# Layer 0's score matrix from its upper blocks, the lower ones by transposition, in a two-layer graph attention kernel

**Trace summary.** The page is one execution under the profiler, slowest core; times in us unless marked ns, Lnnn a source line. Parts: engine busy times, 40 slices in busy tenths (PEclk is TensorE's granted clock), DMA queues, the critical chain, the costliest instruction groups (busy, mean ns, idle before and its releaser), DMA issues.

```text
span 2111.5 us, 27625 instructions
## 1 busy us (share of the span) xinstructions
PE 1991.5 (94%) x9613; PEld 1200.0 (57%) x9613; DVE 1756.2 (83%) x3346; ACT 989.7 (47%) x1265; POOL 389.5 (18%) x290
## 2 busy tenths in 40 slices
PE   3879999999999999999999999999999999999984
PEld 3765555656555655655665555566555556665521
DVE  2558889797988979898897988979798897979785
ACT  1665454454546445454545445454554544545310
POOL 2110212212022221202222120222202121120101
PEclk9989999999999999999999999999999999999987
DMA  4211112021210302111030211202121120200000
GB/s 115 70 50 51 31 41 80 21 84 35 63 41 22 99 22 80 31 60 51 21 101 20 70 32 53 68 21 90 32 65 36 41 80 21 90 1 21 1 20 21
DMA packets 168788, 102.89 MB, mean 49 GB/s; under 512 B 4799, under 2 KB 168642, under 8 KB 168642
## 3 DMA queue, kind: packets, MB, share of 16 engines
q1 hardware_dynamic: 168576, 100.94, 15.8%
q10 hardware_dynamic: 66, 0.01, 0.0%
HBM read 84.17 MB, written 16.78 MB: 48 GB/s over the span
## 4 chain that ended last, share of the span: by engine, by line
DVE 48%; PE 30%; issue 14%; ACT 2%; DMA 2%; POOL 2%; DVEq 1%; SPq 0%; POOLq 0%; ACTq 0%
DVE f_qs L1155 21%; PE f_e_ps L721 11%; PE f_n_ps L813 8%; PE f_n_ps L776 4%; DVE f_ahT_pT_lo L1092 3%; DVE f_xs L1099 2%; DVE f_ahT_pT_hi L1092 2%; PE f_e_ps L727 2%; DVE f_stats L1052 2%; DVE f_hT_hs_lo L1060 2%; DMA f_adj<-in_adj 2%; DVE f_xb L1219 1%; PE f_e_ps L766 1%; DVE f_y L1172 1%; DVE f_y L1168 1%
## 5 line engine op out<-in xcount | busy, mean ns | idle before, releaser
L813 PE MATMUL f_n_ps<-f_qs,f_hb 128*65 128x512 f32 x2048 | 932.3, 595 | 12.1 <-DVE f_qs L1155 7.0
L1155 DVE SCALAR_TENSOR_TENSOR f_qs<-f_ub,f_V,f_mT 128x1024 f32<-128x1024 f32 x512 | 668.5, 1324 | 10.6 <-PE f_n_ps L813 8.3
L813 PEld LDWEIGHTS f_n_ps<-f_qs,f_hb 128*65 128x65 f32 x2048 | 267.6, 138 | 478.2 <-issue 434.0
L921 ACT ACTIVATE f_T<-f_e_ps 128x1024 f32<-128x1024 f32 x128 | 131.0, 1024 | 280.0 <-PE f_e_ps L727 280.0
L1067 DVE CUSTOM_DVE_ANT_0 f_T<-f_e_ps,f_T 128x1024 f32<-128x1024 f32 x128 | 156.2, 1220 | 114.1 <-issue 61.8
L721 PE MATMUL f_e_ps<-f_hT_hs_hi,f_ahT_pT_hi 128*128 128x512 f32 x512 | 236.3, 461 | 4.8 <-DVE f_ahT_pT_lo L1061 4.8
L721 PE MATMUL f_e_ps<-f_hT_hs_lo,f_ahT_pT_hi 128*128 128x512 f32 x512 | 201.8, 394 | 0.0
L721 PE MATMUL f_e_ps<-f_hT_hs_hi,f_ahT_pT_lo 128*128 128x512 f32 x512 | 201.7, 394 | 0.0
L1356 POOL TENSOR_TENSOR f_hrstd<-f_hvar,half 128x32 f32<-128x32 f32 x16 | 118.4, 7402 | 438.8 <-DVE f_hvar L1190 438.8
L1365 POOL TENSOR_SCALAR f_off<-f_adj 128x1024 bf16<-128x1024 uint32 x120 | 152.2, 1268 | 192.1 <-DMA f_adj<-in_adj 151.3
L1352 POOL TENSOR_TENSOR f_idle_p<-one 128x1 f32<-128x1 f32 x96 | 38.1, 397 | 782.7 <-DMA f_adj<-in_adj 782.7
(11 more groups left out here) (142 smaller groups left out, 2630.6 us busy)
## 6 DMA issues: line engine op xcount, KB each, us to landing
f_adj<-in_adj SPq DMA_DIRECT2D x120, 512.0 KB, 3.8
f_xs<-in_x SPq DMA_DIRECT2D x16, 1024.0 KB, 5.6
out<-f_y SPq DMA_DIRECT2D x16, 1024.0 KB, 4.5
f_qs<-in_adj SPq DMA_DIRECT2D x8, 512.0 KB, 6.0
wa<-in_L_gnn_W SPq DMA_DIRECT2D x4, 64.0 KB, 2.2
aT<-in_L_gnn_a SPq DMA_DIRECT2D x4, 1.0 KB, 2.2
attn_rows<-in_L_gnn_a_src ACTq DMA_DIRECT2D x1, 5.0 KB
attn_rows<-in_L_gnn_a_dst ACTq DMA_DIRECT2D x1, 5.0 KB
```

Source lines behind the costliest of these rows:

```text
L813: last = pe.matmul(n_ps[0:E + 1, half_, :], hb[:, j, h, :], qs[u % Q_RING][:, half_ * 512:(half_ + 1) * 512], start=(j == 0), stop=(j == R ...
L921: act.activation(T[:, r, :], flat(e_ps[r % 2][:]), ACT.Relu, scale=4.0).then_inc(S["pos_ready"], 1)
L1155: dve.scalar_tensor_tensor(qs[u % Q_RING][:], ub[h], V[:, j, h:h + 1], mT[p][:, j, :], ALU.max, ALU.mult)\
```

**Starting point.**

| | before |
|---|---|
| median of 3 runs | 2117.01 us (2115.05 to 2118.24) |
| the profiled execution | 2113.62 us, span 2111.5 us |
| TensorE (PE) busy | 1991.5 us, 94% |
| TensorE weight loads (PEld) busy | 1200.0 us, 57% |
| VectorE (DVE) busy | 1756.2 us, 83% |
| ScalarE (ACT) busy | 989.7 us, 47% |
| GpSimd (POOL) busy | 389.5 us, 18% |
| chain that ended last | DVE 48%, PE 30%, issue 14%, ACT 2% |
| mean granted TensorE clock | 0.985 of full speed |

**Task.**

```python
# layer 0, for each of the 16 graphs
h = relu(layernorm(x))
e = leaky_relu(einsum('bid,bjd->bij', h * a_0[:, 0], h), 0.2)   # e is symmetric in i and j
scores = where(adj == 1, e, -9e15)
x = x + softmax(scores, -1) @ h
# layer 1: 4 heads of 64 columns
h = relu(layernorm(x))
hw = einsum('bnd,hde->bhne', h, W)
w = leaky_relu(e_src[..., :, None] + e_dst[..., None, :], 0.01)  # from hw, a_src and a_dst
att = softmax(where(adj == 0, -1e9, w), -1)
out = layernorm(relu(att @ hw + bias) + hw) * gamma + beta
x = x + out
```

**Patch.**

`scores` computes for tile r only the columns from 128r on. Since the unmasked scores are symmetric, the blocks left of the diagonal are transposes of blocks of earlier tiles: the new `keep_raw` on ScalarE copies the unmasked columns right of the diagonal of tile r into the places of `T` where the later tiles find them, and `scores` of a later tile turns them by TensorE into its PSUM tile. The mask is added afterwards, in the new `mask_scores`. The projection of layer 1 is made in three pieces (rows 0 to 3, 4 and 5, 6 and 7) with tiles 0, 1 and 2; `turn_ends`, `spread_tops`, `turn_u` and `spread_u` come two tiles later than before, and no unit is left in the first part on TensorE (`EARLY` = 0). ScalarE's and VectorE's lists are reordered. Two semaphores (`s_ready`, `raw_ready`) are added to the list.

```diff
--- before.py
+++ after.py
@@ -48,7 +48,7 @@
 SUM_PRODUCTS = ((0, 0), (0, 1), (1, 0))
 
 SUM_AT = [8 + 2 * i for i in range(R)]
-EARLY = 4
+EARLY = 0
 HEAD_AT = [9, 17, 26]
 TURN_AT = 24
 TURN1_AT = 31
...
@@ -714,18 +714,31 @@
                     need(pe, S["h1T_ready"], g * C)
                 if r >= 2:
                     need(pe, S["t_ready"], n - 1)
-                for half_ in range(2):
-                    cols = slice(half_ * 512, (half_ + 1) * 512)
+                for half_ in range(r // 4, 2):
+                    first = max(r * P, half_ * 512)
+                    cols = slice(first, (half_ + 1) * 512)
                     for c in range(C):
                         for i, (a, b) in enumerate(PRODUCTS):
-                            pe.matmul(e[:, half_, :], ahT[a][:, c, r * P:(r + 1) * P], hT[b][:, c, cols],
-                                      start=(c == 0 and i == 0), stop=False)
-                    if half_ == 0:
-                        need(pe, S["off_ready"], n + 1)
-
-                    for kk in range(4):
-                        last = pe.matmul(e[:, half_, kk * P:(kk + 1) * P], off[:, half_ * 4 + kk, r * P:(r + 1) * P], identb[:],
-                                         start=False, stop=(kk == 3))
+                            last = pe.matmul(e[:, half_, first - half_ * 512:512], ahT[a][:, c, r * P:(r + 1) * P], hT[b][:, c, cols],
+                                             start=(c == 0 and i == 0), stop=False, skip_group_check=True)
+                if r > 0:
+                    need(pe, S["raw_ready"], g * (R - 1) + r)
+                for q in range(r):
+                    last = pe.matmul(e[:, q // 4, (q % 4) * P:(q % 4 + 1) * P], T[:, r, q * P:(q + 1) * P], ident[:], is_transpose=True,
+                              start=(q == 0 and r >= 4), stop=False, skip_group_check=True)
+                last.then_inc(S["s_ready"], 1)
+
+            def mask_scores(g, r):
+
+                n = g * R + r
+                e = e_ps[r % 2]
+                if r < R - 1:
+                    need(pe, S["raw_ready"], g * (R - 1) + r + 1)
+                need(pe, S["off_ready"], n + 1)
+
+                for kk in range(R):
+                    last = pe.matmul(e[:, kk // 4, (kk % 4) * P:(kk % 4 + 1) * P], off[:, kk, r * P:(r + 1) * P], identb[:],
+                                     start=False, stop=(kk % 4 == 3), skip_group_check=True)
                 last.then_inc(S["e_ready"], 1)
 
             def turn_low(g):
...
@@ -766,10 +779,11 @@
                     last = pe.transpose(h1T_in[:, r // 4, (r % 4) * P:(r % 4 + 1) * P], h1[:, r, c * P:(c + 1) * P], ident[:])
                 last.then_inc(S["h1T_psum"], 1)
 
-            def project(g):
-                need(pe, S["h1T_ready"], g * C + C)
-                need(pe, S["nT_ready"], g * H)
-                for r in range(R):
+            def project(g, rows):
+                if rows[0] == 0:
+                    need(pe, S["h1T_ready"], g * C + C)
+                    need(pe, S["nT_ready"], g * H)
+                for r in range(*rows):
                     if r >= 2:
                         need(pe, S["hw_ready"], g * R + r - 1)
                     for c in range(C):
@@ -843,27 +857,25 @@
                     if do2 and r == 0:
                         turn_head(g - 2, H - 1, tiles)
                     if do1:
-                        if r == 0:
-                            project(g - 1)
-                        if r == 1:
+                        if r < 3:
+                            project(g - 1, ((0, 4), (4, 6), (6, R))[r])
+                        if r == 3:
                             turn_ends(g - 1)
-                        if r == 2:
+                        if r == 4:
                             spread_tops(g - 1)
-                        if r == 3:
+                        if r == 5:
                             turn_u(g - 1)
-                        if r == 4:
+                        if r == 6:
                             spread_u(g - 1, 0)
                             spread_u(g - 1, 1)
-                        if r == 5:
-                            spread_u(g - 1, 2)
-                            units(0, 2)
-                        if r == 6:
-                            spread_u(g - 1, 3)
-                            units(2, EARLY)
+                    if do0:
+                        mask_scores(g, r)
+                if do1:
+                    spread_u(g - 1, 2)
                 for u in range(EARLY, UNITS):
-                    if do0 and u == 6:
+                    if do0 and u == 4:
                         turn_low(g)
-                    if do0 and u == 7:
+                    if do0 and u == 5:
                         spread_low(g)
                     if do0 and u in SUM_AT:
                         sum0(g, SUM_AT.index(u), do1)
@@ -876,6 +888,8 @@
                         turn_h1(g, 0, g + 2 if more else 0)
                     if do1:
                         unit(g - 1, u)
+                        if u == 0:
+                            spread_u(g - 1, 3)
             turn_h(0, 0)
             turn_h(0, 1)
             passes(pe, one_pass)
@@ -912,11 +926,17 @@
                     act.activation(hT[0][:, c, cols], e_ps[c][:, half_, :], ACT.Copy)
                     act.activation(ahT[0][:, c, cols], e_ps[c][:, half_, :], ACT.Copy, scale=aT[:, c, 0:1]).then_inc(S["hT_ready"], 1)
 
+            def keep_raw(g, r):
+
+                if r == 0:
+                    need(act, S["pT_lo_ready"], g * R)
+                    need(act, S["mt_ready"], g * R)
+                need(act, S["s_ready"], g * R + r + 1)
+                rest = flat(e_ps[r % 2][:])[:, (r + 1) * P:].rearrange("p (q j) -> p q j", j=P)
+                act.activation(T[:, r + 1:R, r * P:(r + 1) * P], rest, ACT.Copy).then_inc(S["raw_ready"], 1)
+
             def positive(g, r):
                 n = g * R + r
-                if r == 0:
-
-                    need(act, S["pT_lo_ready"], g * R)
                 need(act, S["e_ready"], n + 1)
                 act.activation(T[:, r, :], flat(e_ps[r % 2][:]), ACT.Relu, scale=4.0).then_inc(S["pos_ready"], 1)
 
@@ -944,10 +964,11 @@
                 need(act, S["q_ready"], (g - 1) * UNITS + (c + 3) * R)
                 act.activation(h1T[:, c, :], flat(h1T_in[:]), ACT.Copy).then_inc(S["h1T_ready"], 1)
 
-            def copy_hw(g):
-                need(act, S["y_ready"], g * H)
-                need(act, S["hbias_ready"], g)
-                for r in range(R):
+            def copy_hw(g, rows):
+                if rows[0] == 0:
+                    need(act, S["y_ready"], g * H)
+                    need(act, S["hbias_ready"], g)
+                for r in range(*rows):
                     need(act, S["pj_ready"], g * R + r + 1)
                     act.activation(hw[:, r, :], n_ps[:, r % 2, 0:WF], ACT.Copy).then_inc(S["hw_ready"], 1)
 
@@ -975,26 +996,31 @@
                 if do1:
                     copy_h1T(g - 1, 1)
                 for r in range(R):
-                    if do0 and r == R - 1:
+                    if do0 and r < R - 1:
+                        keep_raw(g, r)
+                    if do1:
+                        if r < 3:
+                            copy_hw(g - 1, ((0, 4), (4, 6), (6, R))[r])
+                        if r == 5:
+                            copy_uT(g - 1)
+                        if r == 6:
+                            copy_u(g - 1, 0)
+                    if do0 and r > 0:
                         edges(g, p, r - 1)
                     if do0:
                         positive(g, r)
                     if do1:
-                        if r == 0:
-                            copy_hw(g - 1)
-                        if r == 2:
+                        if r == 4:
                             factors(g - 1)
-                        if r == 3:
-                            copy_uT(g - 1)
-                        if r == 4:
-                            copy_u(g - 1, 0)
+                        if r == 6:
                             copy_u(g - 1, 1)
-                        if r in (5, 6):
-                            copy_u(g - 1, r - 3)
-                    if do0 and 0 < r < R - 1:
-                        edges(g, p, r - 1)
+                        if r == 7:
+                            copy_u(g - 1, 2)
                 if do0:
                     split_h(g)
+                if do1:
+                    copy_u(g - 1, 3)
+                if do0:
                     edges(g, p, R - 1)
                 for i in range(R):
                     if do0:
@@ -1234,48 +1260,46 @@
 
                 if do2:
                     head(g - 2, H - 1)
-                if do0:
-                    leaky(g, 0)
                 if do2:
                     tail_variance(g - 2)
                     tail_centre(g - 2)
+                if do0:
+                    leaky(g, 0)
+                    leaky(g, 1)
+                if do2:
```

(42 more changed lines are left out.)

**Estimate beforehand.** It took TensorE and VectorE as both full after the scores: the last `leaky` 5 us earlier, 8.9 us more VectorE work behind it, about +2.7 us in 15 passes, +40 us, giving 2157 us, range 2075 to 2195.

**After the run.** Run time went up by 7.2%.

The changed kernel takes 2267.64 us (median; 2259.73 to 2270.11) against 2116.03 us for the kernel before: a ratio of 1.0718, with a 95% interval of 1.0702 to 1.0734. It is slower by about 151 us.

What follows compares the result with a forecast made beforehand.

Steps and rivals of the forecast that it cites:

- The last `leaky`: End of the scores' stretch: VectorE's last step there was put only about 5 us earlier, 43 us instead of 48.
- a ring with VectorE: Among the score tiles: positive, leaky and edges follow one another, about 3.5 us a tile, against about 2 us of TensorE work.
- about 8.9 us more work behind the last `leaky`: After the scores: five more VectorE units and `tail_gamma`, 8.9 us, lie where VectorE is already full.
- The net is +3 to +4 us a pass, +40 us in all: Whole pass: +3 to +4 us, less over-serializing, about +2.7 us in 15 passes, +40 us in all.
- the forecast's own sum: Whole pass: scores' end about 5 us earlier, 8.9 us more VectorE work after it, net +3 to +4 us.
- TensorE gains 5 us a pass, 80 us in all: Score matmuls: about 13 us instead of 23.0, less 4 to 5 us for transposes and fixed cost, if TensorE alone bounded.
- The halved clock: TensorE near the scores' end: half clock causes most of the loss; fillers would return 6 us a pass; no chance given.
- The new order alone: All engines' lists: reordering, not mirrored scores, costs the time; with whole score tiles 2200 us or more; no chance given.

**Why the prediction missed the size.**

The direction was right (slower), but 2157 us, range 2075 to 2195, was forecast and 2267.64 us measured: +41 us forecast, +151 us found, almost four times as much.

**The main cause: VectorE and TensorE wait for each other over the bias of layer 0.** After the last score tile two tiny TensorE steps turn and spread the smallest score before VectorE and ScalarE can go on with the exponentials. In the new order TensorE does no unit of layer 1 among the scores, and units 0 to 3 stand ahead of the first step, unit 4 ahead of the second. From the smallest score to the bias 11.0 us pass instead of 3.9, and VectorE works only 4.2 of them. With nothing changed but the places of these two steps, and of VectorE's part of the same chain, in the lists, that stretch is 4.1 us and the kernel takes 2172.35 us: about 95 of the 151 us.

Point by point:

- *The last `leaky`, VectorE's last step on the scores, comes 43 us after the first score matmul instead of 48.* Right: 43.0 us, against 49.1 before.
- *ScalarE's new order, `edges(r-1)` ahead of `positive(r)`, makes a ring with VectorE that paces the tiles.* Right in kind. The last two `leaky` start 3.37 us apart, where the forecast had about 3.5 us a tile; the four before them, with other work between, start 3.7 to 5.7 us apart. With the two swapped back the last `leaky` comes at 39.5 us, and the kernel takes 2222.27 instead of 2267.64 us. With whole score tiles in the new order it comes at 43.4 us: the tiles' pace hardly depends on TensorE's work.
- *VectorE has about 8.9 us more work behind the last `leaky`, where it is already full.* Right: VectorE's busy time in the stretch from the bias on rises from 69.6 to 78.3 us, and the stretch from 72.5 to 80.5 us.
- *The net is +3 to +4 us a pass, +40 us in all.* This is the step that failed. The sum took all the time after the last `leaky` as VectorE's work and left out the wait in between: -6.1 + 8.0 us were in it, +7.1 us were not. It counted the five units and `tail_gamma` that VectorE makes later and never priced the four units that TensorE makes later, at 932.3 / 512 = 1.82 us each; they went right ahead of the chain on which both engines depend. With the bias chain freed, what is left is the forecast's own sum: the average of thirteen passes in its trace is 128.5 us, against 124.8 us before the change, +3.7 us, and the kernel takes 2172.35 us, near the forecast 2157.
- *TensorE gains 5 us a pass, 80 us in all.* Right in the work, not in the time. Its busy time fell by only 30 us in all, and for 3 to 13 us of each pass its matmuls ran at half rate; with the bias chain ahead and `edges` behind `positive`, at a mean clock of 0.978, it fell by 81 us (1991.5 to 1910.0). None of the gain reached the end in the new order: it took 2256.05 us with whole score tiles and 2267.64 us with mirrored ones.

Two rivals fell as the main cause. The halved clock adds to the loss but is the smaller part: in passes with full clock between the smallest score and the bias that stretch still lasts 9.5 us, against 3.7 us before and 3.1 us with the chain moved; at the lower clocks it grows to as much as 12.7 us. The kernel that takes 2172.35 us has the same mean clock (0.963 against 0.960), and keeping TensorE busy among the scores moved the slow stretch without a gain (2275.01 us). The new order alone is not the only thing that costs either: the mirrored scores in the old order took 2234.34 us, since there the late masks of tiles 5 and 6 stand behind units that wait for VectorE, and the last `leaky` came at 58.7 us. That reading is from the trace; no run moved those masks. The two losses do not add up; each order puts a short step that VectorE waits for behind long matmuls.

What stays open: with the bias chain ahead and `edges` behind `positive` the kernel still takes 2140.66 us, 1.2% more than before. Much of that goes with the clock: the seven of thirteen passes in its trace that show a mean clock of 1.00 take 124.7 to 125.5 us, as before the change (124.1 to 125.5), and the six others 125.7 to 127.5 us. This compares passes of one trace; no run held the clock full throughout. Nor was it tried to put units back among the scores.

**What to carry to other kernels.**

Work taken out of a stage and put behind it stands ahead of something else: before moving it, look at which short step on the critical path comes next in that engine's list, and put that step first. Here two steps of well under 1 us, each behind long matmuls, cost 95 us. Work saved on an engine was worth nothing here in a stretch that a ring between two other engines paced. The windows between three events of a pass showed where the time went, while the busy totals did not; compare several passes, since the clock differs from one to the next.

**What the runs showed that was not expected.**

- TensorE's granted clock fell to half for 3 to 13 us of a pass in the changed kernel. In the pass with the longest such stretch it did so after one in which TensorE was still busy 7.54 of 10 us, with single waits of at most 1.7 us among the scores.
- In the trace of the changed kernel with `edges` behind `positive`, at full clock, score matmuls of 128 columns started 0.11 to 0.12 us apart, as those of 256 columns did, and those of 512 columns 0.23 us apart: from 256 columns down a shorter one saved nothing.
